# Adding a causal mask to decay exponents with TensorE instead of clipping on ScalarE and VectorE

### What does this kernel compute?

```python
# layer 0: 48 heads of 64 channels, state of 128
dA = jnp.exp(A * dt_t)[..., None, None]
h = dA * h + B_t[..., :, None] * x_t[..., None, :]
y_t = jnp.einsum('bhnp,bhn->bhp', h, C_t) + D_param[None, :, None] * x_t
...
# layer 3: 32 heads of 64 channels, state of 64
decay = jnp.exp(-jnp.exp(a_log))
states = states * dec[:, :, None, None] + xt[..., None] * bt[:, :, None, :]
yt = jnp.einsum('bhpn,bhn->bhp', states, ct) + xt * D
```

### What was edited?

In both parts the mask is added in PSUM by TensorE: a matmul of the bf16 identity with the bf16 mask (0 or -1e30), repeated for the two diagonal blocks of 128 columns, accumulates onto the differences of each head. The exponential then reads `pd` directly. The Relu pass, the zeroing of the B-C products and the two VectorE minimum passes are gone, with their semaphores. In the first part the release of `pd` also comes after the first matmul into `ph`.

```diff
@@ mamba2_stream, tensor engine
-                            pe.wait_ge(clipped, u)
+                            pe.wait_ge(dec_done, u)
...
-                            nc.tensor.matmul(out[:, 0:S], lhs[:, 0:P], rhs, start=True, stop=True)
+                            nc.tensor.matmul(out[:, 0:S], lhs[:, 0:P], rhs, start=True, stop=False)
                         for out, lhs, rhs in pairs:
-                            last = nc.tensor.matmul(out[:, S:SC], lhs[:, P:S], rhs[:, P:S], start=True, stop=True)
-                        last.then_inc(pd_done, 1)
+                            nc.tensor.matmul(out[:, S:SC], lhs[:, P:S], rhs[:, P:S], start=False, stop=False)
                         two = slice(64 * (j % 2), 64 * (j % 2) + 35)
                         nc.tensor.matmul(ph[:, 0:S], pick[two, :], right[two, j // 2, :], start=True, stop=True)
+                        for out, lhs, rhs in pairs:
+                            last = nc.tensor.matmul(out[:, 0:SC].rearrange("p (n c) -> p n c", c=P)[:, 0:3:2, :],
+                                                    identb[:, :], maskT[:, None, :].broadcast_to([P, 2, P]),
+                                                    start=False, stop=True)
+                        last.then_inc(pd_done, 1)
@@ mamba2_stream, scalar engine
-                        nc.scalar.activation(dec[:, u % 2, :, :], pd[:, :, 0:SC], ACT.Relu, scale=-1.0
-                                             ).then_inc(clipped, 1)
+                        nc.scalar.activation(dec[:, u % 2, :, :], pd[:, :, 0:SC], ACT.Exp).then_inc(dec_done, 1)
                         act.wait_ge(ph_done, u + 1)
                         nc.scalar.activation(ec[:, u % 2, :], ph[:, 0:S], ACT.Exp).then_inc(ec_done, 1)
-                        act.wait_ge(clipped, u + 1)
-                        nc.scalar.activation(dec[:, u % 2, :, :], dec[:, u % 2, :, :], ACT.Exp, scale=-1.0
-                                             ).then_inc(dec_done, 1)
@@ mamba2_stream, vector engine
-                        dve.wait_ge(dec_done, v + 1)
                         if jv == 0:
                             dve.wait_ge(pt_read, m3_ready(bv))
-                            now = m3[:, bv % 2, :].rearrange("p (n c) -> p n c", c=P)[:, 0:3:2, :]
-                            link(nc.vector.scalar_tensor_tensor(
-                                out=now, in0=maskT[:, None, :].broadcast_to([P, 2, P]), scalar=-1.0, in1=now,
-                                op0=ALU.is_ge, op1=ALU.mult))
@@ log_decays (used by mamba3_heads)
     for out, left, right in pairs:
-        nc.tensor.matmul(out[:, 0:S], left[:, 0:P], right, start=True, stop=True)
+        nc.tensor.matmul(out[:, 0:S], left[:, 0:P], right, start=True, stop=False)
     for out, left, right in pairs:
-        last = nc.tensor.matmul(out[:, S:S + P], left[:, P:S], right[:, P:S], start=True, stop=True)
+        nc.tensor.matmul(out[:, S:S + P], left[:, P:S], right[:, P:S], start=False, stop=False)
...
+    for out, left, right in pairs:
+        last = nc.tensor.matmul(out.rearrange("p (n c) -> p n c", c=P)[:, 0:3:2, :], identb[:, :],
+                                maskT[:, None, :].broadcast_to([P, 2, P]), start=False, stop=True)
@@ mamba3_heads, scalar engine
-                    act.wait_ge(masked, 2 * j + 2)
+                    act.wait_ge(diff_done, j + 1)
@@ mamba3_heads, vector engine
-                        dve.wait_ge(diff_done, j + 1)
-                        for e in range(2):
-                            now = pd[:, e, 0:SC].rearrange("p (n c) -> p n c", c=P)[:, 0:3:2, :]
-                            nc.vector.tensor_tensor(now, now, maskT[:, None, :].broadcast_to([P, 2, P]),
-                                                    ALU.min).then_inc(masked, 1)
```

More of the change, by code:

```diff
@@ L386, in mamba2_stream @@
 def mamba2_stream(nc, g, w_in, w_out, h0, chan, heads, pick, rowsL, rowsR):
-    res, xT, xn, ident, maskT = g["res"], g["xT"], g["xn"], g["ident"], g["maskT"]
+    res, xT, xn, ident, identb, maskT = g["res"], g["xT"], g["xn"], g["ident"], g["identb"], g["maskT"]
     I = g["in"]
@@ L470, in mamba2_stream @@
             "sum_done", "z_done", "thz_done", "sz_done", "yg_done", "out_done", "sg_done")
-        (dt_act, dt_dve, split_done, ms_done, log_done, guess, v_chain, res_done, clipped) = st.sem(
-            "dt_act", "dt_dve", "split_done", "ms_done", "log_done", "guess", "v_chain", "res_done", "clipped")
+        (dt_act, dt_dve, split_done, ms_done, log_done, guess, v_chain, res_done) = st.sem(
+            "dt_act", "dt_dve", "split_done", "ms_done", "log_done", "guess", "v_chain", "res_done")
         EDGE = 7
@@ L902, in row3, with log_decays @@
     return rows[at:at + n, h // groups, :]
-def log_decays(nc, outs, rowsL, rowsR, heads, groups):
+def log_decays(nc, outs, rowsL, rowsR, heads, groups, identb, maskT, last_rows=()):
     pairs = [(out, row3(rowsL, h, groups, 6), row3(rowsR, h, groups, 6)) for out, h in zip(outs, heads)]
     for out, left, right in pairs:
-        nc.tensor.matmul(out[:, 0:S], left[:, 0:P], right, start=True, stop=True)
+        nc.tensor.matmul(out[:, 0:S], left[:, 0:P], right, start=True, stop=False)
     for out, left, right in pairs:
-        last = nc.tensor.matmul(out[:, S:S + P], left[:, P:S], right[:, P:S], start=True, stop=True)
+        nc.tensor.matmul(out[:, S:S + P], left[:, P:S], right[:, P:S], start=False, stop=False)
+    for out, lhs, rhs in last_rows:
+        nc.tensor.matmul(out, lhs, rhs, start=True, stop=True)
+    for out, left, right in pairs:
+        last = nc.tensor.matmul(out.rearrange("p (n c) -> p n c", c=P)[:, 0:3:2, :], identb[:, :],
+                                maskT[:, None, :].broadcast_to([P, 2, P]), start=False, stop=True)
     return last
@@ L2925, in mamba3_heads @@
 def mamba3_heads(nc, g, name, m):
-    ident, maskT = g["ident"], g["maskT"]
+    ident, identb, maskT = g["ident"], g["identb"], g["maskT"]
     w_in, chan, rowsL, rowsR = m["w_in"], m["chan"], m["rowsL"], m["rowsR"]
@@ L2950, in mamba3_heads @@
             "exp_done", "g_done", "y_done", "ys_done", "yz_done", "sq_done", "summed")
-        masked = st.sem("masked")
         with st.block() as block:
@@ L2967, in _ @@
                             pe.wait_ge(exp_done, j)
-                        log_decays(nc, [pd[:, e, 0:SC] for e in range(2)], rowsL, rowsR, (2 * j, 2 * j + 1),
-                                   L3_G).then_inc(diff_done, 1)
+                        log_decays(nc, [pd[:, e, 0:SC] for e in range(2)], rowsL, rowsR, (2 * j, 2 * j + 1), L3_G,
+                                   identb, maskT).then_inc(diff_done, 1)
                         if j >= 1:
```

### What does the profiler show before the change?

One profiled execution on the slowest core, in us unless ns is written; L12 is line 12 of the kernel. 1 busy time (PEld: TensorE's weight loads), 2 busy tenths in 40 slices (PEclk: granted clock), 3 DMA queues, 4 the chain that ended last, 5 costly groups with the idle time before them and its releaser, 6 DMA issues. The chain is left out here.

```text
span 2523.8 us, 34829 instructions
## 1 busy us (share of the span) xinstructions
PE 2035.3 (81%) x11321; PEld 1310.5 (52%) x11337; DVE 1786.3 (71%) x3894; ACT 1356.7 (54%) x2603; POOL 603.6 (24%) x639
## 2 busy tenths in 40 slices
PE   4999999986776665883885797496989899967978
PEld 3666667654333333562664253354767666632545
DVE  5878788766999999655886783765636363667835
ACT  5877777765778786454432366532423333352651
POOL 1333333324665662101641100201101010110000
PEclk9999999998667676796887699588999999986989
DMA  5000000002111100502401300060000000033000
GB/s 204 1 4 1 4 1 4 1 11 76 51 50 49 52 26 21 152 3 40 98 1 37 90 3 19 1 241 2 1 2 0 2 0 2 1 88 86 21 36 17
DMA packets 60207, 94.53 MB, mean 37 GB/s; under 512 B 9275, under 2 KB 47755, under 8 KB 57463
## 3 DMA queue, kind: packets, MB, share of 16 engines
q1 hardware_dynamic: 56780, 87.81, 11.3%
q0 software_dynamic: 1728, 4.22, 0.7%
q10 hardware_dynamic: 1536, 0.49, 0.1%
HBM read 80.53 MB, written 10.49 MB: 36 GB/s over the span
## 5 line engine op out<-in xcount | busy, mean ns | idle before, releaser
L1259 DVE SCALAR_TENSOR_TENSOR moe_acc<-moee_eo,moe_wsel,moe_acc 128x256 f32<-128x256 bf16 x512 | 238.0, 536 | 0.6
L1125 POOL TENSOR_SCALAR moee_ex<-moee_ex 128x1024 bf16<-128x1024 bf16 x48 | 184.2, 3838 | 128.3 <-ACT moee_ex L1180 120.4
L762 DVE SCALAR_TENSOR_TENSOR l_acc<-l_px,l0w_chan,l_acc 128x253 f32<-128x253 f32 (+2 forms) x288 | 137.7, 478 | 92.0 <-POOL l_acc L730 91.5
L1161 PE MATMUL moee_po<-moee_db,moee_hb 96*128 96x256 bf16 (+1 forms) x768 | 153.7, 377 | 12.8 <-DVE moee_hb L1275 7.7
L1188 ACT CAST moee_eo<-moee_po 128x512 bf16<-128x512 f32 x224 | 119.8, 590 | 76.9 <-PE moee_po L1161 76.5
L1146 PE MATMUL moee_pu<-moe_xb,moee_wb 128*128 128x512 bf16 x192 | 76.6, 543 | 91.7 <-DVE moee_ub L1245 91.7
L1161 PEld LDWEIGHTS moee_po<-moee_db,moee_hb 96*128 96x128 bf16 (+1 forms) x768 | 99.5, 132 | 75.8 <-issue 18.1
L351 PE MATMUL ln_pt<-ident,xn 128*128 128x128 f32 x176 | 39.9, 419 | 94.8 <-DVE xn L282 94.8
L1693 ACT ACTIVATE l3xa_ex<-l3xa_pS 128x512 f32<-128x512 f32 x128 | 74.0, 605 | 75.3 <-PE l3xa_pS L1606 71.0
L502 PE MATMUL l_pz<-xT,l0w_w_in 128*128 128x256 f32 x384 | 110.4, 411 | 2.5 <-DVE l_sz L806 2.5
L1693 ACT ACTIVATE l2a_ex<-l2a_pS 128x512 f32<-128x512 f32 x128 | 73.9, 605 | 71.2 <-PE l2a_pS L1606 66.7
(11 more groups left out here) (616 smaller groups left out, 5655.5 us busy)
## 6 DMA issues: line engine op xcount, KB each, us to landing
moe_wf<-in_moe_up SPq DMA_DIRECT2D x48, 256.0 KB, 2.6
l3w_w_in<-in_l_w_in SPq DMA_DIRECT2D x1, 8224.0 KB, 25.8
m1b_bc<-bc_rows SPq DMA_DIRECT2D x16, 512.0 KB, 5.8
l0w_w_in<-in_l_w_in SPq DMA_DIRECT2D x1, 6448.0 KB
moe_df<-in_moe_down SPq DMA_DIRECT2D x48, 128.0 KB, 2.6
l_qs<-parts_q SPq DMA_DIRECT2D x36, 128.0 KB
l0w_w_out<-in_l_w_out SPq DMA_DIRECT2D x1, 3072.0 KB
parts_q<-l_pieces SPq DMA_DIRECT2D x16, 192.0 KB, 2.5
```

The costliest lines, as they stand in the source:

```text
L762: nc.vector.scalar_tensor_tensor(out=a, in0=px[:, 0:S - (L0_CONV - 1 - c)], scalar=w, in1=a, op0=ALU.mult, op1=ALU.add).then_inc(tap_done, 1)
L1125: nc.gpsimd.tensor_scalar(ex[:, i % 4, :], ex[:, i % 4, :], 1.0, MOE_BIG, ALU.add, ALU.min).then_inc(one_plus, 1)
L1161: last = nc.tensor.matmul(po[:, t, :], hb[rows, j % H, t * P:(t + 1) * P], db[rows, j % H, :], start=(n == 0), stop=(n == len(parts) - 1))
L1259: last = nc.vector.scalar_tensor_tensor(out=acc[:, t, :], in0=eo[:, e % 2, t, :], scalar=wsel[:, t, e:e + 1], in1=acc[:, t, :], op0=ALU.mu ...
```

### How long did it take before?

| | |
|---|---|
| median of 3 runs | 2539.23 us (2525.71 to 2541.15) |
| the profiled execution | 2525.71 us, span 2523.8 us |
| PE busy | 2035.3 us, 81% |
| DVE busy | 1786.3 us, 71% |
| ACT busy | 1356.7 us, 54% |
| first part's units | from about 49 to 540 us of the span |
| later part's units (four sequences) | from about 1755 us on |

### Faster or slower?

New time over old: 1.0082, so slower.

With the change the kernel takes 2555.62 us (median of 9, 2545.82 to 2563.92); before, measured beside it, 2532.92 us (median of 9, 2525.71 to 2541.15). The ratio is 1.0082, 95% interval 1.0063 to 1.0101: slower by 0.8%, or 20.8 us (0.0082 x 2533; the interval is 16 to 26 us, and the two medians differ by 22.7).

A forecast was written before the change was run, and what follows sets the result against it. The prediction took TensorE to pace both stages: 160 units times 0.24 us of added matmuls are 38 us, less about 5 us at sequence ends, +33 us, giving 2,572 us, range 2,550 to 2,592.

The forecast's parts named there:

- TensorE paces both parts, and the passes taken away are off its path: Both stages: TensorE busy 50.00 of 50 us and 94.98 of 100; removed ScalarE 0.82 us, VectorE 0.77 us a unit off the path.
- The two added matmuls forecast at 0.24 us a unit: Every unit of both parts: 512 added bf16 columns on TensorE, 0.24 us a unit, 38 us over 160 units.
- issue gaps: On TensorE: some added matmul time may fall into short gaps; 0.15 to 0.32 us a unit held possible.
- About 5 us back from the ends of the sequences: Ends of 8 sequences: the shorter chain to the exponential shows there, some 0.6 us each, about 5 us back.
- the sum, +33: Whole kernel: 38 us for added matmuls, about 5 us given back at sequence ends, +33 us in all.
- The other side: First stage: ScalarE paces; unit falls to VectorE's 4.6 us, 96 times 0.3 us, about 2,510 us; faster by over 1%: 0.05.

### Why was the prediction right in direction and too high?

The kernel became 20.8 us slower (ratio 1.0082, 1.0063 to 1.0101). The main cause is that the change adds two bf16 matmuls of 256 columns to each of 160 units on TensorE, the engine that paces both parts, and each unit grew by 0.13 us (4.92 to 5.05 and 5.14 to 5.27), which is 20.8 us over 160 units. With the matmuls added and all the old clipping on ScalarE and VectorE kept, the kernel was just as slow: 2558.18 us, ratio 1.0087, with the same units. The measured 2555.62 us lie in the forecast range of 2,550 to 2,592, near its lower end. Slower by over 1% had been given a chance of 0.78; the loss stayed within 1%, which had been given 0.17.

**TensorE paces both parts, and the passes taken away are off its path: right.** With the mask matmuls left out as well as the old passes (no causal mask at all), the units stayed at 4.92 and 5.14 us. The saved time on ScalarE, 0.86 us a unit (the forecast took it for 0.82), became waiting: its wait before the tanh of the z projection went from 7.5 us in 7 cases to 92.6 us in 96. The Trainium skill, page Perfetto Trace Analysis, section Tensor Engine Instruction (MATMUL, LD_WEIGHTS), says that TensorE's end times are computed and not observed; a busy share alone would therefore not have settled it, and the run without mask matmuls did.

**The two added matmuls forecast at 0.24 us a unit: the slot right, the price too high. This is the term that missed.** The two matmuls occupy 0.23 us, but net they cost 0.13. The prediction's 160 x 0.24 = 38 us should have been 160 x 0.13 = 21. It looked for the relief in issue gaps and called 0.15 to 0.32 us possible; the true value lies just under that. What it missed is what stands behind the new matmuls: an f32 matmul with a full-width weight load. Before, that load came right after matmuls of only 6 or 35 rows, a change in the shape of the weights; in the first part it began together with its own matmul (403.38 and 403.39), and the next matmul started 0.63 us on. Behind a full-width mask matmul it begins 0.11 us ahead and the next start comes after 0.53 us. The change of shape now falls on the load of the bf16 identity, where it costs about 0.01 us (0.12 us from a single mask matmul to the next start, 0.11 for a further one) and not 0.10. This happens once: with one mask matmul the unit grew by 0.02 us (ratio 1.0005), with four by 0.35 us (ratio 1.0212), the second pair at its full 0.22.

The Trainium skill, page TensorE: Matmul & The Clock Gate, section Architectural detail, says that the queue of TensorE can pull weight loads ahead of matmuls in flight. This case agrees behind the mask matmuls, where the f32 load began 0.11 us ahead of its own matmul; behind the 35-row matmul it began only 0.01 us ahead. The Trainium skill, page TensorE: Matmul & The Clock Gate, section The mechanism, says that a load is pulled ahead when it goes to another row group or to the background weight buffer, and, from its traces, that it overlaps only when the row group differs. Here, in the run with one mask matmul, a load over all 128 rows began together with a matmul over all 128 rows (both at 401.10), 0.12 us ahead of its own matmul, so by measurement the row group need not differ; which buffer it went to no run shows.

What decides in this case is whether the shape of the weights changes. In a unit of the first part before, the load began early behind weights of its own shape (by 0.22 us for 128 x 128 and for 128 x 64), and together with its matmul, within 0.01 us, at every change: 128 x 128 after 35 x 128, 128 x 64 after 128 x 128, and 128 x 128 after 128 x 64. The last two change no rows and no data type, so neither few rows nor bf16 in front is the condition. The Trainium skill, page TensorEngine Tiling (Array Packing), section Key Properties, says that a change of tiling mode drains TensorE; the exposed loads fit it, but no run here changed the shape of those matmuls, so that reason is argued and not shown.

**About 5 us back from the ends of the sequences, where the shorter chain to the exponential shows: not settled.** With no mask matmuls the kernel took 5.3 us less than before (ratio 0.9979, 0.9964 to 0.9994), the size that was expected; but between the run with the old passes kept and the whole change there are only 1.3 us (1.0087 and 1.0082, with overlapping intervals), and no stretch of a trace shows the gain.

**The starting point.** The forecast of 2,572 us stood on a median of 2539.23 us from 3 runs; nine runs gave 2532.92. Of the 16 us between forecast and result, 6 are this; the other 10 are the sum, +33 where the medians are 22.7 apart, and that is the matmul term.

**The other side.** The strongest way to a faster kernel was that ScalarE paces the first part, with about 2,510 us. Taking a whole pass off it left the unit at 4.92 us: it does not. The trace before already said so: ScalarE waited 79.9 us there, in 90 cases, for TensorE's x projection. The 4.6 us of work a unit that the forecast gave to ScalarE, and to VectorE, are sums of the durations of instructions whose records overlap; by busy time, 39.20 and 42.97 us in a stretch of 50, they are about 3.9 and 4.2 us of the 4.92.

### What carries over to other kernels?

Before moving elementwise work onto TensorE, look whether TensorE waits: here it did not, both other engines had spare time, their passes were free, and 0.13 us in each of 160 units of the full engine were not. Price an added matmul by the distance between the starts of its neighbours, and look also at the weight load of what follows it: a matmul set before a load that was exposed was nearly free here the first time (0.02 us), while each further one cost its full slot (0.11 us). Durations of overlapping records do not add up to an engine's work; its busy time in the stretch does. To see whether an "idle" saving pays, run the removal and the addition separately; each is a small edit, and here they gave 0.9979 and 1.0087.

### What did the runs show of the hardware?

Full-width bf16 matmuls of 256 columns with the same identity as weights follow each other every 0.11 us at the full granted clock, and a single one ahead of an exposed f32 weight load added only 0.02 us to a unit of 4.92. The repeated load of the same weights showed no cost that could be told apart: two pairs in a row took 0.23 and 0.22 us for two matmuls each, and 256 columns at 2.4 GHz alone are 0.107 us. A weight load began 0.11 to 0.22 us ahead of its matmul behind weights of the same shape, also when both covered all 128 rows, and, in the units read here, within 0.01 us of it wherever the shape changed; for a 128 x 128 f32 load that cost 0.10 us. A stretch of the same code differed by 13 us between two executions of 2,550 us, with mean granted clocks of 0.862 and 0.849, so a difference of 20 us has to be read from units or from many runs, not from two spans.
